# Layers 2 and 3 of a tile placed inside the next tile's triples, and VectorE's work per tile cut into five parts

## The diff under test

The fields of group c are cut in two, so a tile has five parts in place of four, and the mixed products are made in two pieces, the second after the whole of the preceding triples. The copies of groups a and c into `diag` go from VectorE to ScalarE for all tiles. The dense part of layer 1 is no longer computed for three tiles ahead and added by VectorE: it becomes four matmuls of each tile's layer 1, and ScalarE adds the bias in four activations. TensorE runs 12 matmuls on the identity after layer 1 (and 8 ahead of the first triples), then two runs of the next tile's triples, layer 2, three runs, layer 3, and the remaining eleven runs. In the setup more one-column memsets stand between VectorE's additions, and two long additions are cut into three each.

```diff
-PARTS = [(0, C0), (C0, B0), (B0, 23), (23, FIELDS)]
-PLACE = {0: (0, 0), 1: (1, 0), 2: (0, N_A), 3: (1, N_C)}
+C1, B1 = C0 + 5, B0 + 5
+PARTS = [(0, C0), (C0, C1), (C1, B0), (B0, B1), (B1, FIELDS)]
+PLACE = [(0, 0), (1, 0), (1, C1 - C0), (0, N_A), (1, N_C)]
...
         tower_ps = [zh_ps, h1_ps, zy_ps]
-        WARM_UP = 16
+        WARM_UP, WARM_UP_TRIPLES, WARM_UP_LOOP = 16, 8, 12
         W1_BANK = FOLDS % BANKS
...
+            apart_at = itertools.count()
+            def let_pool_read():
+                at = next(apart_at)
+                nc.vector.memset(apart[:, at:at + 1], 0.0)
...
             dve.wait_ge(halved, 1)
             for j in range(FIELDS):
                 at, i = pairs_with(j)
+                if j % 4 == 3:
+                    let_pool_read()
                 last = nc.vector.tensor_tensor(w1s[:, at:at + j + 1 - i], w1_sb[:, i:j + 1, j],
                                                w1_sb[:, j, i:j + 1], ALU.add)
             last.then_inc(w1s_made, 1)
             def both_ways(dst, rows, cols):
+                let_pool_read()
                 return nc.vector.tensor_tensor(dst, w1_sb[:, rows, cols],
                                                w1_sb[:, cols, rows].rearrange("h j i -> h i j"), ALU.add)
...
-            def multiply_mixed():
-                shape = [P, N_A, N_C, SLOTS]
+            def multiply_mixed(part):
+                first, stop = PARTS[part]
+                shape = [P, N_A, stop - first, SLOTS]
                 mixed = pairs[:, :, ROWS1 + SINGLES:ROWS].rearrange("p s (a c) -> p a c s", c=N_C)
                 a_rows = in_psum(0, 0, C0).rearrange("p (a s) -> p a s", s=SLOTS).unsqueeze(2).broadcast_to(shape)
-                c_rows = emb_t[:, C0:B0, :].unsqueeze(1).broadcast_to(shape)
-                return nc.vector.tensor_tensor(mixed, c_rows, a_rows, ALU.mult)
+                c_rows = emb_t[:, first:stop, :].unsqueeze(1).broadcast_to(shape)
+                return nc.vector.tensor_tensor(mixed[:, :, first - C0:stop - C0, :], c_rows, a_rows, ALU.mult)
...
             def multiply_late(n):
-                place_fields(n, 2)
-                place_diag(2)
-                multiply_same(2, range(*PARTS[2]))
                 place_fields(n, 3)
-                place_diag(3).then_inc(diag_ready, 1)
-                multiply_same(3, range(*PARTS[3])).then_inc(pairs_ready, 1)
+                place_diag(3)
+                multiply_same(3, range(*PARTS[3]))
+                place_fields(n, 4)
+                place_diag(4).then_inc(diag_ready, 1)
+                multiply_same(4, range(*PARTS[4])).then_inc(pairs_ready, 1)
...
             dve.wait_ge(fold_used, FOLDS)
-            mixed = fold2[:, :, SINGLES:ROWS2].rearrange("h b (a c) -> h b a c", c=N_C)
-            hand_over(mixed, cross_a[:, :, OWN_A:CROSS_A].rearrange("h a (c b) -> h b a c", b=N_B)).then_inc(mixed_added, 1)
+            def add_mixed(source):
+                mixed = fold2[:, :, SINGLES:ROWS2].rearrange("h b (a c) -> h b a c", c=N_C)
+                for a in range(0, N_A, 3):
+                    last = hand_over(mixed[:, :, a:a + 3, :], source[:, :, a:a + 3, :])
+                return last
+            add_mixed(cross_a[:, :, OWN_A:CROSS_A].rearrange("h a (c b) -> h b a c", b=N_B)).then_inc(mixed_added, 1)
             for l in range(N_B):
                 last = add_higher(2, l)
             last.then_inc(high_added, 1)
...
-            place_fields(0, 1)
-            copy_singles(1)
-            multiply_mixed().then_inc(mixed_ready, 1)
-            multiply_same(1, range(*PARTS[1]))
+            for part in (1, 2):
+                place_fields(0, part)
+                copy_singles(part)
+                last = multiply_mixed(part)
+                multiply_same(part, range(*PARTS[part]))
+            last.then_inc(mixed_ready, 1)
             multiply_late(0)
-            def add_dense(n):
-                dve.wait_ge(h1_ready, n + 1)
-                if n:
-                    dve.wait_ge(h1_used, n)
-                nc.vector.tensor_tensor(h1_sum[:], h1_ps[:].rearrange("p (m r) -> p m r", r=P),
-                                        dense_h1[:, :, n * P:(n + 1) * P], ALU.add).then_inc(h1_summed, 1)
-            dve.wait_ge(dense_used, TOP1 // P)
             for n in range(1, TILES):
                 dve.wait_ge(pairs_ready, n)
-                if n == 1:
-                    dve.wait_ge(diag_shared, 2)
+                dve.wait_ge(diag_shared, 2 * n)
                 place_fields(n, 0)
                 place_fields(n, 1)
                 dve.wait_ge(tri_ready, RUNS * (n - 1) + RUNS2)
                 copy_singles(0)
                 copy_singles(1)
-                multiply_mixed().then_inc(mixed_ready, 1)
+                multiply_mixed(1)
                 dve.wait_ge(tri_ready, RUNS * n)
                 multiply_same(0, range(*PARTS[0]))
                 multiply_same(1, range(*PARTS[1]))
-                place_diag(0)
-                place_diag(1)
-                add_dense(n - 1)
+                place_fields(n, 2)
+                copy_singles(2)
+                multiply_mixed(2).then_inc(mixed_ready, 1)
+                multiply_same(2, range(*PARTS[2]))
                 multiply_late(n)
...
             last.then_inc(w1_ps, 1)
-            pe.wait_ge(dense_in, 16)
-            pe.wait_ge(dense_w_in, 16)
...
-                if m >= len(tower_ps):
-                    pe.wait_ge(dense_used, m - len(tower_ps) + 1)
-                nc.tensor.matmul(tower_ps[m % len(tower_ps)][:, 0:(TILES - 1) * P], wt1d_sb[:, m * P:(m + 1) * P],
-                                 dense_sb[:, 0:(TILES - 1) * P], start=True, stop=True).then_inc(dense_ready, 1)
-            pe.wait_ge(dense_used, TOP1 // P)
...
-            def make_triples(n):
-                pe.wait_ge(mixed_ready, n + 1)
-                pe.wait_ge(diag_ready, n + 1)
-                if type(n) is int:
-                    pe.wait_ge(diag_shared, 2)
-                for run in range(RUNS):
+            def make_triples(n, runs=range(RUNS)):
+                if 0 in runs:
+                    pe.wait_ge(mixed_ready, n + 1)
+                    pe.wait_ge(diag_ready, n + 1)
+                    pe.wait_ge(diag_shared, 2 * (n + 1))
+                for run in runs:
                     if run == RUNS2:
                         pe.wait_ge(pairs_ready, n + 1)
                     if run < RUNS2:
...
                 shared = type(n) is int
-                dense_n = dense_sb[:, (TILES - 1) * P:TILES * P]
-                parts = range(3) if shared else (1, 2)
-                for part in parts:
+                dense_n = dense_sb[:, n * P:(n + 1) * P] if shared else dense_sb[:, bass.ds(n * P, P)]
+                for part in range(3):
                     if part:
...
                         first = m in ((0, TOP1 // P // 2) if shared else (0,))
-                        last = nc.tensor.matmul(bank[:, cols], weight, x, start=(part == parts[0] and first),
+                        last = nc.tensor.matmul(bank[:, cols], weight, x, start=(part == 0 and first),
                                                 stop=(part == 2), skip_group_check=True)
                 last.then_inc(h1_ready, 1)
             def layer2(n):
                 shared = type(n) is int
                 order = [0, 2, 1, 3] if shared else list(range(TOP1 // P))
-                if not shared:
-                    pe.wait_ge(h1_used, n + 1)
                 for c in order:
-                    if shared and c < TOP1 // P // 2:
-                        pe.wait_ge(h1_used, TILES + c)
                     if shared and c >= TOP1 // P // 2:
                         pe.wait_ge(h1_used_dve, c - TOP1 // P // 2 + 1)
+                    else:
+                        pe.wait_ge(h1_used, n * (TOP1 // P) + c + 1)
                     for m in range(TOP2 // P):
                         bank = h2_dve_ps if shared and m >= TOP2 // P // 2 else h2_ps
                         last = nc.tensor.matmul(bank[:, m * P:(m + 1) * P], wt2_sb[:, c, m * P:(m + 1) * P],
...
...
             def layer3(n):
-                pe.wait_ge(h2_used, n + 1)
+                shared = type(n) is int
                 for c in range(TOP2 // P):
-                    if type(n) is int and c == TOP2 // P // 2:
-                        pe.wait_ge(h2_used_dve, 1)
+                    if shared and c >= TOP2 // P // 2:
+                        pe.wait_ge(h2_used_dve, c - TOP2 // P // 2 + 1)
+                    else:
+                        pe.wait_ge(h2_used, n * (TOP2 // P) + c + 1)
...
+            pe.wait_ge(turned_used, n_turned)
+            pe.wait_ge(emb_ready, len(PARTS) - 1)
+            keep_warm(WARM_UP_TRIPLES)
             make_triples(0)
-            pe.wait_ge(turned_used, n_turned)
+            pe.wait_ge(dense_in, 16)
+            pe.wait_ge(dense_w_in, 16)
             pe.wait_ge(vecs_in, 16)
             pe.wait_ge(top_in, 32)
             with pe.Fori(0, TILES - 1) as n:
```

(57 more changed lines are left out.)

## The computation

```python
e = jnp.stack([tbl_0[ids[:, 0]], ..., tbl_25[ids[:, 25]]], axis=1)          # (512, 26, 32)
def cin(x_prev, x0, W, b):
    return jnp.einsum('bik,bjk,hij->bhk', x_prev, x0, W) + b[None, :, None]
x1 = cin(e, e, W1, b1)
x2 = cin(x1, e, W2, b2)
z = jnp.sum(jnp.concatenate([x1, x2], axis=1), axis=-1)                      # (512, 256)
h = jnp.concatenate([z, dense_ctx], axis=1)                                  # (512, 272)
h = jnp.maximum(h @ W_top1 + b_top1, 0.0)
h = jnp.maximum(h @ W_top2 + b_top2, 0.0)
y = h @ W_top3                                                               # (512, 1)
```

## The kernel as it stood

| what | value |
|---|---|
| median of 3 runs | 183.97 us (181.2 to 185.15) |
| the profiled execution, time | 183.03 us |
| the profiled execution, span | 181.2 us |
| TensorE busy, matmul | 148.2 us (82%) |
| VectorE busy | 110.4 us (61%) |
| GpSimd busy, all but 1% of it gathers | 103.8 us (57%) |
| ScalarE busy | 82.3 us (45%) |
| mean granted TensorE clock | 0.878 |

### Profiler output for the unedited kernel

One profiled execution on the slowest core, in us unless ns is written; L12 is line 12 of the kernel. 1 busy time (PEld: TensorE's weight loads), 2 busy tenths in 40 slices (PEclk: granted clock), 3 DMA queues, 4 the chain that ended last, 5 costly groups with the idle time before them and its releaser, 6 DMA issues. The chain is left out here.

```text
span 181.2 us, 3140 instructions
## 1 busy us (share of the span) xinstructions
PE 148.2 (82%) x1150; PEld 142.3 (79%) x1150; DVE 110.4 (61%) x358; ACT 82.3 (45%) x156; POOL 103.8 (57%) x111
## 2 busy tenths in 40 slices
PE   6999994290299999418999991899999778999984
PEld 6999953290299999417999991789999777999983
DVE  1972999999920099999207999930599993000010
ACT  2166688177025970011579410125891114598021
POOL 5877777777777777777777777777772000000000
PEclk9999995558559999956999998559999969999999
DMA  5961100000000110000001000001000000000000
GB/s 146 377 211 18 13 13 9 11 18 13 14 18 11 15 18 11 15 13 12 18 11 15 14 11 15 14 13 14 11 15 7 0 0 0 0 0 4 0 0 0
DMA packets 5340, 5.06 MB, mean 28 GB/s; under 512 B 2353, under 2 KB 4529, under 8 KB 5330
## 3 DMA queue, kind: packets, MB, share of 16 engines
q0 software_dynamic: 3360, 1.72, 6.1%
q1 hardware_dynamic: 1906, 3.15, 5.0%
q10 hardware_dynamic: 64, 0.07, 0.2%
HBM read 4.93 MB, written 0.00 MB: 27 GB/s over the span
## 5 line engine op out<-in xcount | busy, mean ns | idle before, releaser
L250 POOL DMA_INDIRECT emb<-in_tbl,idx x104 | 102.4, 984 | 32.2 <-issue 31.4
L572 PE MATMUL tri_ps<-diag,pairs 128*99 128x108 f32 (+1 forms) x512 | 57.0, 277 | 8.1 <-DVE diag L217 8.1
L572 PEld LDWEIGHTS tri_ps<-diag,pairs 128*99 128x99 f32 (+1 forms) x512 | 56.3, 189 | 9.2 <-issue 9.2
L736 ACT COPY triples<-tri_ps 99x144 f32<-99x144 f32 (+1 forms) x64 | 41.6, 661 | 22.6 <-PE tri_ps L572 22.6
L320 DVE TENSOR_TENSOR pairs<-emb_t,emb_ps 128x32 f32<-128x32 f32 (+8 forms) x104 | 32.6, 455 | 0.3
L341 DVE STREAM_TRANSPOSE emb_ps<-emb 128x288 f32<-128x288 f32 (+2 forms) x16 | 6.7, 418 | 34.3 <-DMA emb<-in_tbl,idx 34.2
L595 PE MATMUL zh_ps<-triples,fold_t 127*128 127x128 f32 x208 | 24.5, 275 | 0.0
L595 PEld LDWEIGHTS zh_ps<-triples,fold_t 127*128 127x128 f32 x208 | 23.9, 192 | 0.0
L633 PE MATMUL zh_ps<-h_sb,wt_sb 128*128 128x128 f32 x56 | 12.8, 406 | 12.8 <-ACT h_sb L757 12.4
L633 PEld LDWEIGHTS zh_ps<-h_sb,wt_sb 128*128 128x128 f32 x56 | 11.6, 310 | 13.6 <-ACT h_sb L757 12.9
L217 DVE COPY diag<-emb_ps 32x288 f32<-32x288 f32 (+2 forms) x56 | 20.2, 360 | 1.4
(11 more groups left out here) (93 smaller groups left out, 154.4 us busy)
## 6 DMA issues: line engine op xcount, KB each, us to landing
emb<-in_tbl,idx POOLq DMA_INDIRECT x104, 2.4
w_sb<-in_L_rec_W SPq DMA_DIRECT2D x2, 512.0 KB, 5.2
wt_sb<-in_W_top SPq DMA_DIRECT2D x2, 512.0 KB
w_sb<-in_L_rec_W SPq DMA_DIRECT2D x1, 640.0 KB, 7.4
w_sb<-in_L_rec_W SPq DMA_DIRECT2D x1, 338.0 KB, 3.6
idx<-in_ids SPq DMA_DIRECT2D x1, 52.0 KB, 2.2
dense_sb<-in_dense_ctx ACTq DMA_DIRECT2D x1, 32.0 KB, 2.1
wt1d_sb<-in_W_top ACTq DMA_DIRECT2D x1, 32.0 KB, 3.5
```

The costliest lines, as they stand in the source:

```text
L250: nc.gpsimd.indirect_dma_start(out=emb[:, t, col:col + EMB], out_offset=None, in_=tables[f], in_offset=bass.IndirectOffsetOnAxis(ap=idx[:, ...
L572: last = nc.tensor.matmul(tri_ps[0:rows, run % BANKS, q * width:(q + 1) * width], pairs[:, s, first_row:first_row + rows], diag[:, s, :, t ...
L736: nc.scalar.copy(dst[:, slots], tri_ps[0:rows, run % BANKS, 0:PER_BANK * GROUPS * (THIRD - made)].rearrange("p (s g l) -> p s g l", g=GROU ...
```

## Measured

Run time went down by 3.6%.

The changed kernel takes 174.56 us (median of 4; 174.48 to 175.41) where the kernel before took 182.61 us beside it (median of 4; 181.2 to 185.15). The ratio is 0.964, 95% interval 0.9601 to 0.9678: faster. The profiled execution has a span of 172.8 us, 8.4 us less than before (the profiled execution of the kernel before took 183.03 us, 1.8 us more than 181.2); the mean granted TensorE clock is 0.951 for 0.878.

A forecast was written before the change was run, and what follows sets the result against it. The turn from one tile to the next was taken as the bound: 64.25 us and three turns of 31.0 lead to 157.3, a tail of 17.0 to span 174.3, and 176.0 us as time; range 171.5 to 181.0.

The forecast's parts named there:

- The sum of one turn: From the end of one tile's triples to the end of the next: 31.0 us, a little under the gathers' 32.5.
- ScalarE's copies would end last, by a little: Ahead of each next tile's triples: ScalarE's chain ends at 15.6 us, VectorE's part at about 14.
- The start: End of tile 0's triples, from which three turns are counted: 64.25 us as before, leading to 157.3.
- The reading of the kernel before: Before, tile 3's triples start at 151.0 us, some 12 us after their data, behind tile 2's layers 2 and 3.
- The way to the other side: Slow case: TensorE idles before each tile's triples; one tile's run at half clock, 26.4 us for 13.2; time about 188.
- The memsets gave gather time back: Setup memsets give back part of the 1.7 us one gather lost at 7.07; last data near 137 to 139.

## Afterwards

### Why the prediction came out, and where it did not

The main cause, from the runs: the triples of a tile no longer wait for VectorE, and TensorE keeps its clock over what is left of the wait. Before, VectorE's chain behind the landing of group c of the fields (22.4 us from its transposition to the triples' start) paced the kernel: the dense addition in it released layer 2 of the tile before, and VectorE made its last copy into `diag` only 1.2 us ahead of the triples. After, TensorE and ScalarE go round in 31.3 us a tile, and the last triples start at 140.05 us instead of 151.0. Three parts of the change carry it; each was undone alone. With the copies of groups a and c into `diag` put back on VectorE the kernel took 187.61 us, more than the 181.57 of the kernel before beside it. Without the warm-up matmuls it took 184.59 us. With group c in one part again it took 178.56 us, 3.8 us of span lost. These losses add up to far more than the gain, since a longer wait of TensorE also brought the clock down. Nor does the warm-up do it by itself: the warm-up matmuls alone, put on the kernel before, gave 181.82 us for 181.94, ratio 0.9955 (0.9901 to 1.0008). Two parts were not tried alone. One is that the dense part of layer 1 left VectorE. The other is the gathers: with the memsets in the setup the last one is issued 2.7 us earlier (133.41 us for 136.09), and as the triples of the kernel before followed the landing of group c by 22.4 to 22.9 us, the memsets alone could have given that kernel up to about 2.7 of the 8.4 us of span; this is an estimate from these rows, and no run shows it.

- **The sum of one turn was right.** The prediction added layer 1's end at 11.6 us after the triples, 1.2 us of activations, 2.75 us of ScalarE's copies, and 15.4 us of triples with layers 2 and 3 inside, together 31.0 us. Measured: 11.58, 1.14, 2.78 and 15.76; with the small gaps 31.29 us, three times alike.
- **That ScalarE's copies would end last, by a little, was right:** they end at 139.92, VectorE's at 138.23, and the trace names ScalarE as the releaser.
- **The start was mis-sized.** The triples of tile 0 were put at an end of 64.25 us, as before. They end at 61.93: the eight warm-up matmuls ahead of them let them run in 13.23 us, where without them they took 14.66 to 15.81 us. In two of the trial kernels with the same eight they took 14.00 and 14.28 us, so the size of this varies. With three turns 0.3 us longer than forecast that leaves a span of 172.8 for the 174.3 predicted, and a time of 174.56 for 176.0; it is luck that the two misses go against each other.
- **The reading of the kernel before was wrong in one step.** The prediction said that the last triples began 12 us behind the last gather because layers 2 and 3 stood ahead of them, and that VectorE had made all its copies into `diag` when layer 2 started at 146.06 us. It had made the eight of groups a and c; the eight of the last fields followed, from 145.92 on, and the last of them ended at 149.84, 1.2 us ahead of the triples. So the layers held the triples only by that, and otherwise filled a wait. With the new order alone on the kernel before, the triples of tile 1 start 2.3 us earlier (1.3 us of it because group c landed earlier in that execution), but behind 9.15 us of idling and with the first runs at half clock, and the kernel takes 188.22 us, ratio 1.0404 (1.0349 to 1.0459). With the two layers ahead of the triples again and all else changed, it takes 171.93 us, ratio to before 0.9485 (0.9438 to 0.9532), better than the change itself at 0.964 (0.9601 to 0.9678). There layer 2 runs while ScalarE still copies; inside the triples its 1.8 us lie on the path. The sum came out because it counted this cost, not because the order gains anything.
- **The way to the other side was the right mechanism with the wrong size.** It was that TensorE idles in spite of the warm-up and one tile's triples run at half clock throughout, 13.2 us more (added to the 176.0 us forecast that is 189.2, not the 188 that it gives). With the warm-up the last triples did not do so. Without it TensorE idles 3.91 us in the last turn, and the granted clock then is 0.50 for about 6.4 us, the first two runs and layer 2: 2.8 us more in each of the last two turns. The Trainium skill, "TensorE: Matmul & The Clock Gate", in the section "What's actually happening", says that the clock has two levels, 1.2 and 2.4 GHz, set by how busy the engine has been. The windows of this case agree: 0.50, the lower level, in that stretch, and 1.00, the higher, in the same work of the changed kernel, where the third value from the end is the granted clock:

```profile
140.00:145.70 5.70, 5.65 (x56) 5.57 (x56) 0.00 (x0) 2.25 (x6) 0.00 (x0) 1.00 0.00 0
```

- **The memsets gave gather time back, as forecast.** The fourth gather takes 0.94 us for 2.68, and the last gather is issued 2.7 us earlier; its data were there when VectorE transposed them at 136.59 us without a wait, a little ahead of the 137 to 139 forecast. In the changed kernel's last tile VectorE does not wait for a gather after 120.89 us, so part of this is slack; the memsets were not taken out alone. The Trainium skill, "SBUF — State Buffer", in the section "SBUF: two separate sides", says that a VectorE operation with two inputs in SBUF and a GpSimd operation that reads SBUF exclude each other for a whole instruction. The traces agree as far as they go. The gather of 2.68 us, from 7.07 us, stood beside seven additions of VectorE with both inputs in SBUF that followed each other without a break from 7.05 to 8.93, and it ended 0.82 us behind the last of them. In the two trial kernels that left the setup as before, one gather was slow beside the same additions (2.46 and 1.94 us), and it ended 0.84 and 0.83 us behind the last of these additions. In the five profiles with the memsets no gather took more than 1.28 us. But the gather before the slow one, from 5.82 us, took 0.95 us beside shorter additions of the same kind, and no run here changes the memsets alone.

### What to carry to other kernels

Before moving work into a wait, see what ends the wait: here two layers looked like the delay and only filled the time in which another engine was not ready. Shorten that engine's chain first, by giving its copies to an engine with time to spare and by starting on the part of the data that is there. Then look at what the freed engine does while it still waits, since here a wait that was 2.3 us longer cost about its own length again in clock.

### What the runs showed of the hardware

A wait of TensorE cost more than itself. In the last tile, after 1.29 us of idling behind the warm-up the first two runs took 1.72 us; after 3.63 us, with the copies of groups a and c back on VectorE, 3.20; after 3.91 us without warm-up 3.20, and the granted clock stood at 0.50 until layer 2, too, had run in 3.2 us instead of 1.80. Shorter waits cost clock as well: with group c in one part the first two runs of tile 2 took 2.76 us after 2.57 us of idling, and in the kernel before, without warm-up, layer 2 of tile 2 took 3.63 us after 2.05 us, at a granted clock of 0.54. In the kernel with the copies back on VectorE this made a turn 3.8 to 4.9 us longer, where VectorE's own chain was only 2.3 us longer.
